# First chunk of a selective scan set to 512 tokens, a reordered input chain, and activation tables loaded by hand

**Trace summary.** How to read it: one execution, slowest core, us unless ns; L and a number is a source line. 1 busy time by engine, 2 the same in 40 slices (tenths; PEclk the granted TensorE clock), 3 DMA queues, 4 the chain that set the end, 5 groups by cost and what they waited for, 6 DMA issues and landing times.

```text
span 274.2 us, 4011 instructions; the slowest of 8 cores (269.5 to 274.2 us)
## 1 busy us (share of the span) xinstructions
PE 235.5 (86%) x1182; PEld 185.7 (68%) x1182; DVE 186.7 (68%) x377; ACT 175.7 (64%) x388; POOL 116.5 (42%) x144
## 2 busy tenths in 40 slices
PE   8999699995486568968887889999999999897795
PEld 5888485563355437857676668788888987665564
DVE  0216697669999989999989968763114168657643
ACT  2116755998897658998787798864466662663430
POOL 1100792958995899494547841010112321411100
PEclk9999559999589878999999999999999999858869
DMA  7993165117432431312011000000000000000001
GB/s 142 312 337 133 39 69 63 35 47 138 118 102 65 79 76 54 45 19 59 30 50 42 17 0 2 0 2 0 0 0 4 0 1 4 0 0 0 20 2 57
DMA packets 8327, 14.84 MB, mean 54 GB/s; under 512 B 1089, under 2 KB 5601, under 8 KB 8178
## 3 DMA queue, kind: packets, MB, share of 16 engines
q1 hardware_dynamic: 8016, 14.41, 22.4%
q10 hardware_dynamic: 290, 0.17, 0.3%
HBM read 13.99 MB, written 0.59 MB: 53 GB/s over the span
## 4 chain that ended last, share of the span: by engine, by line
PE 58%; DVE 20%; ACT 11%; issue 7%; POOL 3%; DVEq 0%; ACTq 0%; POOLq 0%
PE bank L626 17%; DVE state L1104 9%; PE bank L621 6%; PE da L626 5%; PE y L591 5%; PE bank L679 4%; DVE prod L1117 4%; PE da L543 3%; PE bank L634 3%; ACT da L800 3%; PE c_all L606 2%; ACT L924 2%; PE da L621 2%; ACT g L924 2%; PE y L549 1%
## 5 line engine op out<-in xcount | busy, mean ns | idle before, releaser
L988 POOL TENSOR_TENSOR state<-du,b_sb 128x512 f32<-128x512 f32 (+1 forms) x48 | 78.3, 1636 | 28.5 <-ACT b_sb L873 17.5
L1104 DVE TENSOR_TENSOR_SCAN state<-da,carry,state 128x512 f32<-128x512 f32 (+1 forms) x64 | 62.2, 1002 | 2.6 <-ACT da L800 2.3
L800 ACT ACTIVATE da<-delta,neg_a 128x256 f32<-128x256 f32 (+1 forms) x96 | 51.5, 545 | 18.9 <-DVE state L1104 17.9
L1117 DVE TENSOR_TENSOR prod<-state,c_all 128x512 f32<-128x512 f32 (+1 forms) x48 | 40.5, 844 | 5.9 <-DVE state L1104 2.8
L591 PE MATMUL y<-C,prod 128*128 128x128 f32 x256 | 39.5, 291 | 0.0
L591 PEld LDWEIGHTS y<-C,prod 128*128 128x128 f32 x256 | 33.5, 152 | 5.0 <-issue 2.2
L606 PE MATMUL c_all<-bc,sel_c 96*128 96x256 bf16 (+1 forms) x48 | 16.0, 334 | 22.0 <-DVE prod L1117 20.8
L626 PE MATMUL bank<-g,W 128*128 128x256 f32 x112 | 28.1, 401 | 1.0 <-ACT g L924 0.7
L1016 POOL TENSOR_SCALAR var<-var 128x2 f32<-128x2 f32 x20 | 4.4, 220 | 53.7 <-ACT xn L806 53.7
L626 PE MATMUL bank<-h,W 128*128 128x256 f32 x112 | 26.4, 381 | 0.7 <-ACT h L924 0.7
L626 PEld LDWEIGHTS bank<-g,W 128*128 128x128 f32 x112 | 21.7, 200 | 4.5 <-ACT g L924 1.1
(11 more groups left out here) (228 smaller groups left out, 429.5 us busy)
## 6 DMA issues: line engine op xcount, KB each, us to landing
b_sb<-b_rows SPq DMA_DIRECT2D x16, 256.0 KB, 4.4
b_sb<-b_rows SPq DMA_DIRECT2D x28, 128.0 KB, 3.7
W<-in_w SPq DMA_DIRECT2D x1, 3524.0 KB, 20.3
W<-in_w SPq DMA_DIRECT2D x1, 736.0 KB, 7.5
h<-in_wmod SPq DMA_DIRECT2D x1, 640.0 KB, 10.6
out<-x_in SPq DMA_DIRECT2D x4, 128.0 KB, 1.7
x_in<-in_x SPq DMA_DIRECT2D x1, 384.0 KB, 9.1
W<-in_w SPq DMA_DIRECT2D x1, 256.0 KB, 5.6
```

The lines of the kernel that those rows point to most:

```text
L800: nc.scalar.activation(da[d][:, 0:T], delta[:, d, t0:t0 + T], ACT.Exp, scale=neg_a[:, d * NS + n:d * NS + n + 1]).then_inc(s["da"], 1)
L988: nc.gpsimd.tensor_tensor(state[:, k % RING, :, 0:T], du[:, :, t0:t0 + T], b_sb[:, k % SPREADS, None, 0:T].to_broadcast([P, ND, T]), ALU.m ...
L1104: nc.vector.tensor_tensor_scan(tile, da[d][:, 0:T], tile, carry[:, n, d:d + 1] if c else 0.0, ALU.mult, ALU.add).then_inc(s["state"], 1)
L1117: nc.vector.tensor_tensor(prod[:, k % PRODS, :, 0:T], state[:, k % RING, :, 0:T], c_all[:, None, 0:T].to_broadcast([P, ND, T]), ALU.mult). ...
```

**Old kernel.**

| what | value |
|---|---|
| time, median of 3 runs | 282.08 us (277.34 to 282.90) |
| profiled execution, time | 276.01 us |
| profiled execution, span of the slowest core | 274.2 us (cores 269.5 to 274.2) |
| busy, share of the span | TensorE 86%, VectorE 68%, ScalarE 64%, GpSimd 42% |
| chain that ended last, by engine | TensorE 58%, VectorE 20%, ScalarE 11%, issue 7% |
| mean granted TensorE clock, eight cores | 0.911 to 0.931 |

**Task.**

```python
# _L0_attn_ref (selective scan)
xz = x @ W_in.T;  xs, z = jnp.split(xz, 2, axis=-1)
u = silu(conv4(xs) + conv_b)                       # depthwise, 4 taps
d_in, Bm, Cm = jnp.split(u @ W_x.T, [D_INNER, D_INNER + D_STATE], axis=-1)
delta = jax.nn.softplus(d_in @ W_dt.T + b_dt)
dA  = jnp.exp(delta[..., None] * A)                # 16 states per channel
dBu = delta[..., None] * Bm[:, :, None, :] * u[..., None]
state = state * dA_t + dBu_t;  y_t = einsum('bdn,bn->bd', state, c_t)   # over all tokens
out = ((y + u * D) * silu(z)) @ W_out.T + residual # then layernorm
# _L0_ffn_ref
h = silu(lin(x, w1)) * lin(x, w2);  h = gelu(lin(h, h1));  h = gelu(lin(h, h2));  return lin(h, w3)
# _L1_attn_ref: xp = layernorm(x @ W_in.T); a, b from tanh gates of xp; h_t = a_t h_(t-1) + b_t; h @ W_out.T
# _L1_ffn_ref:  top 2 of 8 experts: gelu(x @ W1[e].T) @ W2[e].T, weighted by the softmax of the two gates
```

**Patch.** The chunks become 512, 256 and 256 tokens, so that rests 0 and 1 belong to the first chunk. TensorE's spreading of the convolution's taps (`prepare_conv`, two matmuls of one row by 512 columns) moves from ahead of the first normalisation to behind it, and the warming matmuls inside the input chain go; the z of the first chunk moves behind the scan's start. ScalarE loads each activation table by an instruction of its own, written ahead of the wait for the data. The places of nearly all steps in BEFORE and BEHIND are new; shown are some of them.

```diff
--- before.py
+++ after.py
@@ -23,11 +23,11 @@
 P = 128
 L = 1024
 
-CHUNKS = [(0, 256), (256, 512), (768, 256)]
+CHUNKS = [(0, 512), (512, 256), (768, 256)]
 NC = len(CHUNKS)
 TMAX = max(n for _, n in CHUNKS)
 
-RESTS = [(0, 0, 256), (1, 256, 256), (1, 512, 256), (2, 768, 256)]
+RESTS = [(0, 0, 256), (0, 256, 256), (1, 512, 256), (2, 768, 256)]
 LANES = 2
 
 FUSED = {(3, "gate"), (3, "hidden1"), (3, "hidden2"), (3, "exp_h")}
@@ -79,9 +79,9 @@
 PRODS = 4
 PAIRED = [0] * NC
 DBU_AHEAD, DA_AHEAD = 3, 1
-FIRST = 4
 STATES = 512 // CHUNKS[0][1]
-WARM = 6
+FIRST = 2 * STATES
+WARM = 7
 
 
 
...
 BEFORE = [
-    ("E", "in_centre", (-3.5, 1.929, 9.5)), ("S", "in_square", (-3.938, 1.5, 21.5)),
-    ("G", "in_root", (-9.5, 1.5, 16.5)), ("V", "in_scale", (-0.917, 6.5, 23.5)),
-    ("S", "in_mod", (-3.875, 11.5, 24.5)), ("E", ("conv_a", 0), (1.071, 13.5, 29.5)),
-    ("E", ("conv", 0), (1.143, 14.5, 32.5)), ("S", ("u", 0), (-3.812, 23.25, 47.667)),
-    ("S", ("u", 1), (-3.75, 23.5, 52.5)), ("E", ("z", 0), (1.357, 20.5, 51.333)),
-    ("V", ("clip", 1), (-0.5, None, None)), ("E", "bc", (1.429, 28.5, 67.5)), ("S", "bc_f", (-3.625, 30.667, 71.333)),
+    ("E", "in_centre", (-0.8, 1.929, 13.5)), ("S", "in_square", (-6.5, 0.5, 12.5)),
+    ("G", "in_root", (-9.5, 5.5, 12.5)), ("V", "in_scale", (-0.923, 8.5, 20.5)),
+    ("S", "in_mod", (-3.917, 8.5, 21.25)), ("E", ("conv_a", 0), (-0.2, 10.25, 22.8)),
+    ("E", ("conv", 0), (1.071, 10.5, 25.25)), ("S", ("u", 0), (-3.833, 10.5, 43.5)),
+    ("S", ("u", 1), (-3.75, 17.5, 44.5)), ("E", ("z", 0), (1.786, 22.6, 27.5)), ("S", ("z", 0), (4.333, 26.5, 50.5)),
+    ("E", "bc", (1.429, 22.4, 67.5)), ("S", "bc_f", (-3.417, 21.75, 71.25)), ("S", "bc_hi", (-3.25, 23.5, 71.5)),
...
 BEHIND = [
-    ("S", ("hidden1", 0), (78.5, 156, 131.5, 183)), ("E", ("hidden1", 1), (79.5, 140.5, 128.5, 179)),
-    ("S", ("hidden1", 1), (80.667, 157, 134.667, 184)), ("E", ("hidden1", 2), (79.75, 150.2, 131.667, 180)),
-    ("S", ("hidden1", 2), (82.5, 160, 135.5, 189)), ("E", ("hidden1", 3), (80.5, 150.4, 134.25, 184)),
-    ("E", ("hidden2", 0), (88.5, 156, 142.5, 188)), ("S", ("hidden2", 0), (89.5, 167, 158, 196)),
-    ("E", ("hidden2", 1), (91.333, 158, 146.5, 192)), ("S", ("hidden2", 1), (92.5, 170, 159, 197)),
-    ("E", ("hidden2", 2), (91.667, 159, 153, 194)), ("S", ("hidden2", 2), (94.5, 172, 165, 200)),
-    ("E", ("hidden2", 3), (94.5, 161, 155, 195)), ("S", ("hidden2", 3), (96.5, 173, 168, 201)),
-    ("S", ("hidden2", "all"), (98.5, 174, 169, None)), ("E", "down", (100.5, 164, 162, 197)),
-    ("S", ("mod", 3), (137.75, 191, 195, 216)), ("E", "gates", (137.333, 189, 193, 218)),
+    ("S", ("hidden1", 0), (84.5, 108.5, 150.5, 177)), ("E", ("hidden1", 1), (85.8, 109.5, 142.5, 183)),
+    ("S", ("hidden1", 1), (86.667, 113.5, 154, 181)), ("E", ("hidden1", 2), (86.333, 118.25, 148.5, 184)),
+    ("S", ("hidden1", 2), (89.667, 119.5, 156, 182)), ("E", ("hidden1", 3), (86.667, 120.667, 155, 187)),
+    ("E", ("hidden2", 0), (94.5, 130.333, 159, 190)), ("S", ("hidden2", 0), (96.5, 128.5, 162, 188)),
+    ("E", ("hidden2", 1), (97.25, 130.5, 161, 191)), ("S", ("hidden2", 1), (98.25, 131.333, 166, 190)),
+    ("E", ("hidden2", 2), (100.5, 132.5, 165, 193)), ("S", ("hidden2", 2), (104.333, 134.75, 168, 192)),
+    ("E", ("hidden2", 3), (100.75, 134.4, 167, 195)), ("S", ("hidden2", 3), (104.5, 135.5, 169, 193)),
+    ("S", ("hidden2", "all"), (104.667, 149.5, 170, None)), ("E", "down", (110.5, 157, 172, 197)),
+    ("S", ("mod", 3), (153, 180, 189, 208)), ("E", "gates", (146.5, 188, 194, 218)),
...
@@ -370,7 +370,7 @@
         state = sb("state", [P, RING, ND, TMAX])
         carry = sb("carry", [P, NS, ND])
         prod = sb("prod", [P, PRODS, ND, TMAX])
-        conv_row = prod[0:1, 0].rearrange("p a b -> p (a b)")[:, 0:ND * TAPS * P]
+        conv_row = prod[0:1].rearrange("p k a b -> p (k a b)")[:, 0:ND * TAPS * P]
 
         yg = u
         xr = x_in
@@ -769,8 +769,6 @@
 
                 pe.wait_ge(s["ones"], 1)
                 warm(WARM)
-                prepare_conv()
-                warm(2)
                 pe.wait_ge(ld["consts"], 16)
                 for phase, c, st in plan["E"]:
                     {"tick": tick, "before": before, "behind": behind}[phase](c, st)
@@ -779,11 +777,29 @@
                         pe.wait_ge(s["cond"], 1)
                         pe.wait_ge(ld["wmod0"], 16)
                         modulation(modp, 0, 2).then_inc(s["mod"], 1)
-                    if (phase, c, st) in (("before", 0, "in_centre"), ("before", 0, "in_spread")):
-                        warm(WARM)
+                        prepare_conv()
 
             @block.scalar
             def _(act):
+                resident = [""]
+
+                def table(name, also=()):
+
+                    if resident[0] != name and resident[0] not in also:
+                        nc.scalar.preload_act_table_set(name)
+                        resident[0] = name
+
+                def table_of(func):
+
+                    if func == ACT.Exp:
+                        table("exp_and_others", ("natural_log_exp_and_others",))
+                    elif func == ACT.Tanh:
+                        table("exp_and_others", ("silu_and_others", "gelu_and_others"))
+                    elif func == ACT.Silu:
+                        table("silu_and_others")
+                    elif func == ACT.Gelu:
+                        table("gelu_and_others")
+
                 act.dma_start(conv_row, rows).then_inc(ld["rows"], 16)
                 act.dma_start(V[:], vecs).then_inc(ld["vecs"], 16)
                 act.dma_start(wm[:, 0:2 * P], wmod[:, 0:2 * P]).then_inc(ld["wmod0"], 16)
@@ -792,6 +808,7 @@
                     if third < ND and 0 <= g + DA_AHEAD < NS * NC:
                         c, n, t0, T = tick_of(g + DA_AHEAD)
                         k, d = g + DA_AHEAD, third
+                        table_of(ACT.Exp)
                         act.wait_ge(s["neg_a"], 1)
                         act.wait_ge(s["delta"], ND * (c + 1))
 
@@ -830,10 +847,12 @@
                         nc.scalar.activation(h_at(t0, T), o[:, 0:T], ACT.Identity, bias=vcol(SA0),
                                              scale=vcol(CA0)).then_inc(s["h"], 1)
                     elif kind == "u":
+                        table_of(ACT.Silu)
                         o = full(act, (c, ("conv", i)))
                         nc.scalar.activation(cut(u[:, i, :], c), o[:, 0:T], ACT.Silu, bias=v("conv_b", i)).then_inc(
                             s["u"], 1)
                     elif kind == "z":
+                        table_of(ACT.Silu)
                         o = full(act, (c, st))
                         zc = z_of(c, i)
                         nc.scalar.activation(zc, o[:, 0:zc.shape[1]], ACT.Silu).then_inc(s["zs"], 1)
@@ -847,14 +866,14 @@
                             s["soft_in"], 1)
                     elif kind == "soft":
 
-                        if c or i == 0:
-                            nc.scalar.preload_act_table_set("natural_log_exp_and_others")
+                        table("natural_log_exp_and_others")
                         if c == 0 and i == 0:
                             nc.scalar.activation(neg_a[:], v("a_log", 0, ND * NS), ACT.Exp).then_inc(s["small"], 1)
                         act.wait_ge(s["soft_in"], clipped(c, i))
                         nc.scalar.activation(skip_of(c, i), skip_of(c, i), ACT.Exp, scale=-1.0 if c else 1.0).then_inc(
                             s["exp_dt"], 1)
                     elif kind == "soft_ln":
+                        table("natural_log_exp_and_others")
                         act.wait_ge(s["exp_dt"], softs(c, i))
                         nc.scalar.activation(skip_of(c, i), skip_of(c, i), ACT.Ln, bias=1.0).then_inc(s["soft"], 1)
                     elif kind == "skip":
@@ -920,9 +939,12 @@
                         place, done = ACTIVATED[kind]
                         if i == "all":
                             if batched(r, kind):
+                                table_of(func)
                                 act.wait_ge(sr["pre"], of(r, "pre", pres(r, kind) + NM))
                                 nc.scalar.activation(own(dst, r), own(dst, r), func).then_inc(sr[done], NM)
                         else:
+                            if not batched(r, kind):
+                                table_of(func)
                             o = full(act, (r, st))
                             if kind == "hidden2" and i == 0:
 
@@ -932,6 +954,7 @@
                                 sr["pre" if batched(r, kind) else done], 1)
                     elif kind == "gates":
 
+                        table_of(ACT.Tanh)
                         if r == 0:
                             nc.scalar.activation(eig[:, 0:1], v("eig"), ACT.Tanh).then_inc(s["small"], 1)
                         for k in range(2):
@@ -1039,8 +1064,6 @@
                 def prepare_first():
                     dve.wait_ge(ld["consts"], 16)
```

(9 more changed lines are left out.)

**Predicted.** VectorE was taken to bound the kernel during the scans, TensorE behind them. Scans ending 1.5 us later less 7.8 us behind them gave about 6 us off 276 to 282 us: 273.5 us, range 265 to 283.

**Effect.** The kernel now needs 4.4% more time.

| | before | changed |
|---|---|---|
| time, median | 279.71 us (4 runs, 274.31 to 282.90) | 288.22 us (4 runs, 287.86 to 295.91) |
| ratio, 95% interval | | 1.0436 [1.0363, 1.0510], slower |
| profiled execution, time | 276.01 us | 287.9 us |
| spans of its eight cores | 269.5 to 274.2 us | 271.4 to 286.0 us |
| mean granted clock of its cores | 0.911 to 0.931 | 0.822 to 0.925 |

What follows compares the result with a forecast made beforehand.

Steps and rivals of the forecast that it cites:

- a first scan 4.5 us later: Input side: longer convolution, matmuls and steps, less the moved tap spreading, z and warming, start the first scan some 4.5 us later.
- VectorE bounds the kernel up to the last scan, TensorE behind it: Whole kernel: VectorE nearly full during the scans (19.18 of 20 us), TensorE full behind them (20.00 of 20 us).
- The doubled convolution, dt, B and C and the steps between them cost 8.5 to 9.5 us: Input side, 512-token first chunk: convolution 3.46 us more, matmuls about 2, longer ScalarE, VectorE and GpSimd steps 3 to 4.
- Moving the spreading of the taps takes away 3.71 us, and z and the warming 1.5: Input side, ahead of the first scan: moved tap spreading saves 3.71 us, z and the warming about 1.5 us.
- Gaps of VectorE in the first ticks give 3 us back: First ticks: 512-token ticks fill VectorE's gaps, worth about 3 us, so the scan ends only 1 to 2 us later.
- The tail gets 7.8 us shorter, 5.2 by products moved ahead of the last tick and 2.6 by table loads: Behind the scan: net three hidden products moved ahead, 1.73 us each, save 5.2 us; two hidden table loads save 2.6.
- The strongest way to the other side: First scan 8 us later, VectorE recovers nothing, last rest's serial steps set the end: 288 us; slower by over 2%: 0.14.

Runs made afterwards that it cites:

- input part alone: Kernel before with tap spreading moved behind the first centring and modulation and the warming inside the input chain removed; 277.22 us, ratio 1.012 [0.999, 1.025].

**Why the prediction was wrong.**

The forecast was 273.5 us (265 to 283): a first scan 4.5 us later of which 3 us are made good during the scans, and a tail 7.8 us shorter. Measured were 288.22 us, 4.4% slower. The main cause is TensorE's granted clock, for which the forecast had no term; without it the kernel took 277 to 279 us, inside the range, but still on the slow side of the kernel before, because two terms of the schedule failed.

**The granted clock, about 3% in that comparison.** In the profiled execution four cores were held at 0.81 or less from 57 to 216 us and spanned 285.0 to 286.0 us, the four others 271.4 to 275.4 us under the same program. All four executions of the changed kernel in that comparison had such cores. In two later comparisons, on two chips, the executions without them took 277 to 279 us. Nothing in the profile before showed this level; that the time before spread from 274 to 283 us may have been a sign of it, as later executions of that kernel with two low cores took 280 to 282 us. How often it comes with either kernel is open: in the later comparisons 4 of 11 executions of the changed kernel had cores with a mean clock under 0.87 and 4 of 25 of the kernel before, which is too few to say that the change calls it. With zeros as input it came in none of 8, which is too few as well. A mean clock shows only long stretches: with the chunks and places of the change alone, six cores were at 0.81 for 4 to 12 us and none had a mean under 0.90.

**The schedule, 1.2 to 1.3%: the later first scan.** In those two comparisons the ratio was 1.013 [1.003, 1.024] and 1.012 [1.007, 1.017]. Medians of the eight cores say where: the first scan comes 8.5 us later (30.5 to 39.0; in other profiles of the changed kernel up to 40.4), the stretch of the scans takes 2.3 us more (147.5 to 149.8, the differences of the medians), and what lies behind the last scan is 7.3 us shorter (93.0 to 85.7): 3.5 us net, and the median span went from 270.4 to 273.6 us. The forecast had 4.5 later, 3 shorter and 7.8 shorter. So it missed the first scan by 4.0 us, the stretch of the scans by 5.3 and the tail by 0.5.

The steps of the prediction, one by one:

- *VectorE bounds the kernel up to the last scan, TensorE behind it.* Right, and more strictly than it was used: with the first scan of the kernel before put off by 10.8 us and hardly anything else changed, the last scan came 10.6 us later and the time rose by 11.4 us (287.44 against 276.07).
- *The doubled convolution, dt, B and C and the steps between them cost 8.5 to 9.5 us.* Nearly right. With the chunks and places alone the first scan came 9.8 us later in the medians. On core 4 it was 9.5 us: 1.4 ahead of the convolution, where the normalisation of twice the tokens has no term in the sum, 3.7 for the convolution and 4.5 behind it. With the whole change core 4 shows 0.9, 3.4 and 4.0 us. One cast on VectorE lies in the last part. It stands in VectorE's order ahead of the first scan and took 2.24 us instead of 0.40, while GpSimd's first product ran (34.26 to 36.61 us). The Trainium skill, "SBUF — State Buffer", section "Who interferes with whom", says that a cast can take the port pair that VectorE shares with GpSimd and that the later of the two then waits for the whole of the other; the cast's end at 36.9 us, 0.3 us behind that of GpSimd's product, agrees. That its 1.8 us reached the first scan is not shown: the scan waited for da, and ScalarE, ahead of da, waited until 38.16 us for a product of TensorE (line 658) on that core.
- *Moving the spreading of the taps takes away 3.71 us, and z and the warming 1.5.* This step failed: of the credit of 5.2 us almost nothing came. (The sum was loose too: 8.5 to 9.5 less 5.2 is 3.3 to 4.3, not 4.5.) With the spreading moved and the warming left out alone, in the kernel before, the first scan came 0.5 us later and the time was 277.22 us, ratio 1.012 [0.999, 1.025]. In the changed kernel the first scan came 0 to 1.3 us earlier with this part, and with the table loads by hand, than without either (39.0 to 40.4 us in its profiles against 40.3). Before, the spreading ran from 3.9 to 7.6 us on most cores, beside the wait for the modulation's weights, which TensorE has to await in either order (on core 0 until 8.60 us before and 8.51 us with the spreading moved). Behind them, its 3.77 us stand in front of the transposition that the convolution needs. Where the weights were there early in that run, the convolution did begin earlier: on core 4 (6.70 us) by 2.8 us, on cores 6 and 1 (7.63 and 7.83 us) by 0.4 and 0.6 us. And the convolution has a second condition, the folded weights of dt just ahead of it in TensorE's order: without the warming TensorE ran them at 0.50, the level of 1.2 GHz. The stretch from 13 to 17 us in the changed kernel's core 3, where these eight matmuls took 3.62 us:

```profile
13.00:17.00 4.00, 4.00 (x12) 3.35 (x12) 0.55 (x1) 0.78 (x1) 0.00 (x0) 0.50 0.98 327
```

  and the same stretch before on core 7, where they took 1.89 us:

```profile
13.00:17.00 4.00, 4.00 (x27) 3.69 (x26) 0.69 (x1) 0.56 (x1) 0.00 (x0) 1.00 0.96 311
```

  The warming goes with it in every profile: with the spreading and warming as before, be it in the kernel before or with the chunks and places alone, they took 1.89 us on all eight cores, and with the warming left out, in either kernel, 2.85 to 3.62 us on the cores of every profile. A row on the chain of waits was counted as a saving because it was on the chain; what could not come earlier was data that landed behind it, and its place in front of that landing cost nothing.
- *Gaps of VectorE in the first ticks give 3 us back.* This is the step of the schedule that missed by most. The gaps in the first ticks were filled as forecast, but others opened later, and the stretch of the scans grew by 2.3 us. Core 4, the first 30 us of the scans and 30 us from 90 us behind the first scan, in the kernel before (VectorE busy 23.94 and 28.95 us):

```profile
31.00:61.00 30.00, 27.05 (x115) 17.63 (x115) 23.94 (x39) 23.19 (x51) 21.72 (x29) 0.85 0.30 46
121.00:151.00 30.00, 23.21 (x153) 19.60 (x154) 28.95 (x39) 23.37 (x50) 17.45 (x23) 1.00 0.22 45
```

  and in the changed kernel (28.24 and 22.31 us):

```profile
39.00:69.00 30.00, 23.39 (x121) 18.50 (x120) 28.24 (x27) 25.32 (x43) 28.42 (x21) 0.85 0.38 100
129.00:159.00 30.00, 27.98 (x151) 23.24 (x150) 22.31 (x37) 27.12 (x53) 18.54 (x24) 1.00 0.25 47
```

  VectorE's idle time until da was there, in the changed kernel's profile, was 9.9 us (median of the cores) instead of 5.8. ScalarE loads its tables 31 times instead of 25 (1.28 us each), as the new places put functions of other tables between more pairs of exponentials. With the chunks and places alone it was 33 loads and 12.6 us, and the scans took 152.1 us. That the loads are the reason for the later gaps is argued from these counts; no run took the loads away and left the new order.
- *The tail gets 7.8 us shorter, 5.2 by products moved ahead of the last tick and 2.6 by table loads.* Right in its sum, 7.3 us, and in part by luck: the chunks and places alone gave 8.4 and the table loads alone 3.2, both more than forecast, and together they do not add up.
- *The strongest way to the other side: first scan 8 us later, nothing given back, a tail that does not shrink, 288 us.* The number came true and the way only by half: the first scan came 8.5 us later and nothing was given back on balance, but the tail did shrink by 7.3 us, and the clock made up the rest. That it names the measured time is luck.

The parts agree with the whole. Table loads alone 0.981 [0.973, 0.990], input part alone 1.012 [0.999, 1.025], chunks and places alone 1.021 [1.012, 1.029]: their product is 1.014, and the whole change gave 1.013 and 1.012 in the later comparisons; with intervals of about 1% on each part this is no sharp test. The 1.044 of the first, divided by 1.013, leaves 3.0% for the clock. The chunk of 512 tokens in front with its new places is thus the largest loss in the schedule, and the table loads its only gain.

**What to carry to other kernels.**

Ask of every piece of work at the head of a kernel what it was waiting beside: a piece that fills a wait for data saves nothing when it is moved, and can cost its whole length where it lands. A matmul that only keeps TensorE busy may be what gives the next ones the higher clock. When gaps are to be filled, look at the whole stretch and not only at the place where they were. When one engine is full from its first to its last instruction of a phase, each microsecond that it starts later is paid at the end; a larger first block has to earn that back behind the phase. And before a time on eight cores is laid to the schedule, look at the span and clock of each core: two groups of cores under one program mean that a part of the difference is not the schedule's.

**What the runs showed of the hardware.**

- TensorE's granted clock can be held at 0.81. In the profiled execution of the changed kernel it was at 0.81, with stretches at 0.50 in between, for 159 us on cores 2, 3, 6 and 7 at once, two cores of each die, while the other two of each die were at 1.00 outside those stretches. It fell at 56.4 to 56.7 us; on core 3 TensorE, VectorE and GpSimd were all but full from 52 to 56 us (4.00, 4.00 and 3.84 us). It came back at about 216 us while TensorE was busy 4.00 of 4 us. In other executions it took single pairs (0 and 1, 4 and 5, or 6 and 7), one whole die with a pair of the other, or all eight cores, by their mean clocks. It struck both kernels; two low cores or more cost the changed kernel 7 to 10 us and the one before 6 to 8. With the chunks and places alone it also came for only 4 to 12 us, on three pairs.
- The Trainium skill, "TensorE: Matmul & The Clock Gate", Part 1, describes a peak-current limiter that takes a whole die to 13/16 of the clock once three of its cores run dense matmuls, holds it while the load lasts, and is not tripped by zeros. The level agrees (0.81). The reach does not: here it mostly took pairs of cores, and in the profiled execution it ended under full load; the measurement decides. None of 8 executions on zeros showed it, which fits but does not prove the last point.
- Without the warming matmuls ahead of them, eight matmuls of 256 columns at the head of the kernel took 2.85 to 3.62 us, and 1.89 to 1.98 us with them, over the eight cores of every profile.
- VectorE's scans and GpSimd's products slow each other. On core 0 of the kernel with seven scans of 512 columns added, all in one buffer of SBUF, the four scans that ran beside GpSimd's products took 1.51, 2.11, 2.10 and 2.10 us, and the three behind them 1.22 us each, the time of the kernel's own scan of that size (1.21 us), which reads one operand from PSUM. In the same stretch GpSimd's four products took 7.68 us instead of 5.12.
